# GpSimd applies the first three layer norms in the first phase, in place of VectorE

**Profile.** How to read it: one execution, slowest core, us unless ns; L and a number is a source line. 1 busy time by engine, 2 the same in 40 slices (tenths; PEclk the granted TensorE clock), 3 DMA queues, 4 the chain that set the end, 5 groups by cost and what they waited for, 6 DMA issues and landing times.

```text
span 990.3 us, 14570 instructions; the slowest of 8 cores (984.5 to 990.3 us)
## 1 busy us (share of the span) xinstructions
PE 801.9 (81%) x4051; PEld 344.5 (35%) x4128; DVE 618.1 (62%) x986; ACT 603.9 (61%) x841; POOL 198.1 (20%) x345
## 2 busy tenths in 40 slices
PE   1665686849998699987777799988888889988867
PEld 1221333324443344433323344433333333333323
DVE  5788869877798877989038754465325432552263
ACT  3598654464565645642254366678887888788800
POOL 2003011311103112030023211152223213420010
PEclk9888798979998899999979999999999999999999
DMA  7779545477654759445985214330221021001102
GB/s 186 178 147 202 88 170 86 159 222 154 204 177 128 260 88 228 132 142 184 256 265 196 65 43 150 108 102 7 77 69 52 12 86 64 23 1 43 43 0 86
DMA packets 43006, 120.81 MB, mean 122 GB/s; under 512 B 3504, under 2 KB 22960, under 8 KB 39728
## 3 DMA queue, kind: packets, MB, share of 16 engines
q1 hardware_dynamic: 32528, 105.19, 33.5%
q0 software_dynamic: 10400, 14.68, 10.6%
HBM read 97.32 MB, written 39.32 MB: 138 GB/s over the span
## 4 chain that ended last, share of the span: by engine, by line
PE 51%; DVE 16%; ACT 12%; issue 11%; DMA 5%; POOL 2%; SPq 1%; DVEq 1%; ACTq 0%; POOLq 0%
PE PTR L640 13%; PE PJB L864 9%; PE PKV L633 6%; ACT XNS L1454 4%; PE PJA L640 4%; PE PJA L633 3%; PE PJB L640 3%; PE PJB L633 3%; PE PKV L841 3%; PE PTR L633 3%; PE PJA L841 3%; DMA X<-x 3%; DVE R L979 3%; PE PTR L648 1%; DMA q_s<-R 1%
## 5 line engine op out<-in xcount | busy, mean ns | idle before, releaser
L1454 ACT ACTIVATE XNS<-PKV 128x1024 bf16<-128x1024 f32 x128 | 130.7, 1021 | 54.1 <-PE PKV L841 51.1
L864 PE MATMUL PJB<-XNS,R 128*128 128x512 bf16 (+3 forms) x624 | 144.5, 352 | 10.4 <-DVE X L1157 8.5
L633 PE MATMUL PKV<-R 128*128 128x512 bf16 x508 | 126.6, 404 | 19.0 <-DVE R L957 12.7
L640 PE MATMUL PTR<-RING,XNS 128*128 128x512 bf16 x371 | 96.4, 393 | 18.1 <-DVE XNS L1189 16.8
L596 POOL TENSOR_SCALAR_AFFINE_SELECT XNS<-XNS 128x256 bf16<-128x256 bf16 x128 | 52.1, 419 | 266.1 <-ACT XNS L1454 232.9
L1454 ACT ACTIVATE XNS<-PJA 128x1024 bf16<-128x1024 f32 x96 | 98.1, 1021 | 0.0
L864 PEld LDWEIGHTS PJB<-XNS,R 128*128 128x128 bf16 x640 | 60.4, 99 | 77.7 <-issue 22.2
L633 PEld LDWEIGHTS PKV<-R 128*128 128x128 bf16 x512 | 51.9, 103 | 90.0 <-issue 38.4
L648 PE MATMUL PTR<-IDENTB,LNB 128*128 128x128 bf16 x512 | 43.6, 235 | 48.2 <-DVE LNB L1046 28.6
L841 PE MATMUL PKV<-R 64*128 64x512 bf16 (+1 forms) x320 | 60.1, 371 | 15.0 <-ACT XNS L1454 12.2
L841 PE MATMUL PJA<-R 64*128 64x512 bf16 (+2 forms) x320 | 55.8, 342 | 15.8 <-ACT XNS L1454 11.9
(11 more groups left out here) (132 smaller groups left out, 1406.8 us busy)
## 6 DMA issues: line engine op xcount, KB each, us to landing
X<-x SPq DMA_DIRECT2D x16, 512.0 KB, 11.9
RING<-wsg_s SPq DMA_DIRECT2D x4, 2048.0 KB, 13.2
x_s<-X SPq DMA_DIRECT2D x12, 512.0 KB, 2.9
RING<-woa_s SPq DMA_DIRECT2D x3, 2048.0 KB, 11.1
RING<-wvb_s SPq DMA_DIRECT2D x3, 2048.0 KB, 11.7
RING<-wq_s SPq DMA_DIRECT2D x3, 2048.0 KB, 10.5
RING<-wkb_s SPq DMA_DIRECT2D x3, 2048.0 KB, 9.5
RING<-x_s SPq DMA_DIRECT2D x12, 512.0 KB, 4.4
```

The costliest lines, as they stand in the source:

```text
L633: ins = t_.matmul(out, w[:, i * 1024 + c0:i * 1024 + c0 + 128], src[:, i * 512:i * 512 + 512], start=(i == 0), stop=(i == 7))
L640: ins = t_.matmul(out, src[:, i * 512 + t * 128:i * 512 + t * 128 + 128], w[:, i * 1024 + h * 512:i * 1024 + h * 512 + 512], start=(i == 0 ...
L864: ins = t_.matmul(PO2[h][:, q0:512], VS[kt // 4][:, va + h * 64:va + h * 64 + 128], pb[:, h * 512:h * 512 + nq], start=(i == 0), stop=(i = ...
L1454: s_.activation(pb, ps[:], AF.Exp, scale=0.125).then_inc(a_exp, 1)
```

**Timings so far.**

- time, median of 3 runs: 993.45 us (993.12 to 994.19)
- profiled execution: 991.85 us, span 990.3 us
- spans of the eight cores: 984.5 to 990.3 us
- granted TensorE clock: 0.936 to 0.946
- busy: TensorE, VectorE, ScalarE, GpSimd: 801.9 (81%), 618.1 (62%), 603.9 (61%), 198.1 us (20%)
- chain that ended last, by engine: PE 51%, DVE 16%, ACT 12%, issue 11%, DMA 5%, POOL 2%

**Reference program.**

```python
def _layernorm(x, axis=-1, eps=1e-5):
    m = jnp.mean(x, axis=axis, keepdims=True)
    v = jnp.var(x, axis=axis, keepdims=True)
    return (x - m) / jnp.sqrt(v + eps)

# attn_a: k, v projections; cumulative sums over t of v*rotor and of v*conj(k shifted), turned back
#         by rotor and by k, scaled by 1/sqrt(t+1), gated, added, then @ Wo
# ffn:    einsum('bsi,oi->bso', x, sign(weight))
# attn_b: causal softmax attention of 16 heads over the whole sequence, with Wq, Wk, Wv, Wo and biases
x = x + _L0_attn_a_ref(_layernorm(x), Wk, Wv, Wo, gate, freqs)
x = x + _L0_ffn_ref(_layernorm(x), weight)
x = x + _L0_attn_b_ref(_layernorm(x), Wq, bq, Wk, bk, Wv, bv, Wo, bo)
x = x + _L0_ffn_ref(_layernorm(x), weight)
```

**Patch.**

`apply` moves from VectorE's program to GpSimd's. There it stands inside `ln`, right behind the root of the two tiles: GpSimd normalises tile 2i and 2i+1, and then goes on to the next pair's mean. TensorE's transposes and the loads of x wait on GpSimd's semaphores. The first chunk's first norm and the fourth norm stay on VectorE.

```diff
@@ -273,7 +273,8 @@
         v_ini, v_fb, v_rt, v_rf, v_r5 = sem("v_ini"), sem("v_fb"), sem("v_rt"), sem("v_rf"), sem("v_r5")
         v_fr, v_p = sem("v_fr"), sem("v_p")
         v_wo, v_ff, v_vv = sem("v_wo"), sem("v_ff"), sem("v_vv")
-        v_ap = (sem("v_ap1"), sem("v_ap2"), sem("v_ap3"), sem("v_ap4"))
+        v_ap, v_ap4 = sem("v_ap"), sem("v_ap4")
+        p_ap = (sem("p_ap1"), sem("p_ap2"), sem("p_ap3"))
         v_e, v_bs, v_mv, v_oc, v_nm = sem("v_e"), sem("v_bs"), sem("v_mv"), sem("v_oc"), sem("v_nm")
         a_rot, a_rab, a_wk, a_sg = sem("a_rot"), sem("a_rab"), sem("a_wk"), sem("a_sg")
         a_t, a_v, a_s, a_ab, a_c = sem("a_t"), sem("a_v"), sem("a_s"), sem("a_ab"), sem("a_c")
...
@@ -416,7 +417,7 @@
                 load_w(5 * k - 1)
                 if j < 2:
                     for t in range(4):
-                        s.wait_ge(v_ap[2], j * 4 + t + 1)
+                        s.wait_ge(p_ap[2], j * 4 + t + 1)
                         s.wait_ge(d_x2[t], j * 16 + 16)
                         load_x(j + 2, t)
                 for t in range(4):
...
@@ -511,6 +512,18 @@
                 chained(g.tensor_tensor(t1, t1, t0, ALU.subtract))
                 g.tensor_tensor(r, t1, NHALF[:], ALU.pow).then_inc(p_ln[n], 1)
                 g.wait_ge(p_ln[n], (k - (n == 0)) * 2 + i + 1)
+                for t in (2 * i, 2 * i + 1):
+                    apply(n, k, t)
+
+            def apply(n, k, t):
+
+                i = (n_tr1, n_tr2, n_tr3)[n](k, t)
+                if i >= 2:
+                    g.wait_ge(t_tr, i - 1)
+                o = n * 4 + t
+                g.tensor_scalar(LNB[:, (t % 2) * 1024:(t % 2) * 1024 + 1024], xt(k, t),
+                                LM[:, o:o + 1], LR[:, o:o + 1], ALU.subtract, ALU.mult
+                                ).then_inc(p_ap[n], 1)
 
             def root(q):
 
...
@@ -668,7 +681,10 @@
 
             def tr(n, i, k, t):
 
-                t_.wait_ge(v_ap[n], k * 4 + t + 1)
+                if n == 0 and k == 0:
+                    t_.wait_ge(v_ap, t + 1)
+                else:
+                    t_.wait_ge(p_ap[n], (k - (n == 0)) * 4 + t + 1)
                 if i >= 2:
                     t_.wait_ge(a_tr, i - 1)
                 elif i == 0:
...
@@ -1036,17 +1052,6 @@
                 v.tensor_tensor(AT[:, s * 512:s * 512 + 512], z_[:, 0], z_[:, 1], ALU.add
                                 ).then_inc(v_p, 1)
 
-            def apply(n, k, t):
-
-                i = (n_tr1, n_tr2, n_tr3)[n](k, t)
-                v.wait_ge(p_ln[n], (k - (n == 0)) * 2 + t // 2 + 1)
-                if i >= 2:
-                    v.wait_ge(t_tr, i - 1)
-                o = n * 4 + t
-                v.tensor_scalar(LNB[:, (t % 2) * 1024:(t % 2) * 1024 + 1024], xt(k, t),
-                                LM[:, o:o + 1], LR[:, o:o + 1], ALU.subtract, ALU.mult
-                                ).then_inc(v_ap[n], 1)
-
             def wo_res(j, t):
                 for h in range(2):
                     x = xt(j, t)[:, h * 512:h * 512 + 512]
...
@@ -1121,24 +1126,12 @@
                         elif s in (6, 7):
                             vv_out(j, 2 * s - 12)
                             vv_out(j, 2 * s - 11)
-                    if k < NCH - 1 and s == 7:
-                        apply(0, k + 1, 2)
-                        apply(0, k + 1, 3)
                     sums(k, s)
                     if k > 0:
                         if s == 0:
                             wo_res(j, 0)
                             frac(k, 1)
                             wo_res(j, 1)
-                        elif s in (1, 2):
-                            apply(1, j, 2 * s - 2)
-                            apply(1, j, 2 * s - 1)
-                        elif s in (4, 5):
-                            apply(2, j, 2 * s - 8)
-                            apply(2, j, 2 * s - 7)
-                    if k < NCH - 1 and s == 6:
-                        apply(0, k + 1, 0)
-                        apply(0, k + 1, 1)
                     turned_back(k, s)
                     if k > 0 and s == 0:
                         wo_res(j, 2)
```

More of the change, by code:

```diff
@@ L587, in bo_add @@
                 else:
-                    g.wait_ge(v_ap[3], 8)
+                    g.wait_ge(v_ap4, 8)
                 g.tensor_tensor(xd(i), xd(i), BVO[:], ALU.add).then_inc(p_bo, 1)
@@ L882, in piece_waits @@
                 elif kind == "tr":
-                    t_.wait_ge(v_ap[3], t + 1)
+                    t_.wait_ge(v_ap4, t + 1)
                 elif kind in ("ff", "vv"):
@@ L1106, in _ @@
                     v.wait_ge(t_tr, t - 1)
-                scaled(t, xt(0, t), v_ap[0])
+                scaled(t, xt(0, t), v_ap)
             for b in range(1, 8):
@@ L1174, in apply4 @@
                 v.wait_ge(t_tr if q < 2 else t_e, 40 if q < 2 else e_tr(q - 2) + 1)
-                scaled(q + 4, xt(3, q % 4) if q < 8 else xd(q - 8), v_ap[3])
+                scaled(q + 4, xt(3, q % 4) if q < 8 else xd(q - 8), v_ap4)
             def piece(m):
```

**Outcome.** Slower: a run takes 4.6% more time than it did.

| | before | after |
|---|---|---|
| time, median | 993.45 us (993.12 to 994.19) | 1039.74 us (1039.08 to 1039.92) |
| ratio to before | 1 | 1.0463, 95% interval 1.0443 to 1.0484 |
| spans of the eight cores | 984.5 to 990.3 us | 1030.3 to 1037.5 us |
| granted TensorE clock | 0.936 to 0.946 | 0.917 to 0.924 |

The kernel is 46 us slower, where 6 us faster had been forecast. All ratios compare fast runs alone, those in which no die ran longer than the other at a lower granted clock. The page of the kernel after: busy time of the engines, then the chain that ended last.

The account below looks back on a forecast made before the run. Up to about 465 us no one engine was taken to bound the kernel: chained waits alternate with unbroken TensorE stretches. Relief 16, less turns 6, less collisions 4, made 6 us faster: 987 us predicted, range 974 to 1006 us.

Parts of the forecast that it names:

- VectorE's relief: First phase: 36 normalisations of 0.816 us and 15.8 us of waiting leave VectorE; 16 us gained on the path.
- six pairs of normalisations on the path: Where the chain runs through VectorE: some six pairs at 1.54 us each, 9 us of work gained.
- half of the wait for roots: VectorE's 15.8 us of waiting for GpSimd's roots: about half counted as on the path, 7 us gained.
- The price of the operation: Normalisation on GpSimd: 2.4 us from its nearest operation of this size, 4.8 us a pair in place of 1.54.
- the turns of the chunks: TensorE, with 8.2 us of matmuls against 6 + 4.8 us on GpSimd, waits about 3 us, twice: 6 us lost.
- The second pair's roots: On GpSimd: six operations like the one of 1.15 us, some 6 us in all, queue behind the first pair's normalisations.
- Collisions: VectorE and GpSimd collide: lengthened normalisations and a VectorE held up by them, 4 us lost.
- the strongest way to a slower time: GpSimd holds up VectorE: a quarter of 86 us, 21 us in place of 4, 1005 us; slower overall 0.32.

**Why the prediction was wrong.**

**The main cause.** The change moves the normalisation of a tile from an engine that does it in 0.816 us to one that takes 3.79 us alone and 4.08 us in the mean, on the way from a tile's sums of squares to its transposes, where TensorE waits for the result. The sum by runs, as ratios to the kernel before: with GpSimd's operation cut to 8 columns 0.9791; with that and the long operations added where nobody but GpSimd waits for them 1.0049; the change as made 1.0463. So, added in this order, a freed VectorE with the normalisation nearly free gives 21 us, GpSimd's load (collisions with VectorE, roots that queue) takes 26 us, and the wait for the result takes 41 us: 46 us slower. In the trace TensorE's wait at the transposes of these tiles went from 28.6 us in 7 waits to 80.3 us in 23; with the load in place and no result to wait for it was 28.0 us.

**What VectorE's relief gives: near.** The forecast put it at 16 us, 9 us for six pairs of normalisations on the path and 7 us for half of the wait for roots, since the rest lies beside stretches that TensorE fills. The run with 8 columns gained 21 us. That also holds what comes of a normalisation that takes next to no time, so the agreement is in part luck, and no run shows which six pairs were on the path.

**The price of the operation: a term mis-sized, since the nearest row was not near.** The forecast took 2.4 us from GpSimd's addition of two 128x1024 float32 tiles. The normalisation reads one such tile, applies two operations with a value for each row, and writes bf16; it took 3.79 us. Of the same operation 640 columns took 2.49 us and 8 columns 0.38 us at the shortest, which makes some 3.3 ns a column beside a fixed 0.36 us. The kernel before had no row of this form on GpSimd, and the forecast didn't say what would follow if it were dearer. By the runs the last 384 columns, which made it dearer than forecast, cost 33 us. The Trainium skill, in GPSIMD Engine Reference, section 4.1, calls elementwise operations with one input "roughly line-rate" on this engine; the measurement, 4.6 times VectorE's time for this form, does not agree.

**Where the length counts: the step that failed.** The forecast charged the wait of TensorE at two places only, the turns of the chunks, where the next chunk's first norm is made, 3 us each. With the operation cut to 640 columns, so that it took 2.5 us, the kernel was still 13 us slower than before (9 us by two of the three runs), not 6 us faster. So the price alone doesn't explain the miss: of its 52 us some 33 came with the dearer operation, and some 19 stood there at the forecast's own price. What failed is that the third norm stood in the sum with no wait at all. From the second chunk on, the steps of a chunk hold the second and the third norm of the chunk before it and, at the turn, the first norm of the next one. TensorE's wait at the transposes by norm, in us, added up from the timeline of one core in each run (cores 6, 6, 5 and 7; the middle columns are the kernel after with GpSimd's operation cut to 8 and to 640 of the 1024 columns):

| | before | 8 columns | 640 columns | after |
|---|---|---|---|---|
| first norm, in the first chunk | 8.0 | 0 | 1.0 | 6.7 |
| second norm, three times | 6.1 | 0 | 1.4 | 4.7 |
| third norm, three times | 0.8 | 5.2 | 20.6 | 37.7 |
| first norm, at the two later turns | 13.8 | 16.8 | 18.9 | 31.2 |

At the forecast's price the two later turns grew by 5 us, close to the 6 us forecast; at the true price by 17 us, and there TensorE waited for the first pair, not for the second as the forecast had it. (The second pair's roots, which it put at some 6 us, took 2.5 us at the last turn.) The third norm went from 0.8 to 20.6 us at the forecast's price, and to 37.7 us as made. The second norm hid its longer operation, without any wait in two of its three chunks. The chain is squares, roots, normalisation, transposes, eviction by ScalarE, and each engine takes its work in order: a TensorE stopped at a transpose holds up the products behind it, ScalarE the evictions (its wait for one group of them went from 21.6 to 57.3 us) and then the sines, VectorE the sums (its wait for ScalarE from 16.8 to 80.6 us). The two chunks with three norms lost 17.2 and 18.1 us, and the chunk without the second and third norms lost nothing.

**Collisions: undersized.** The forecast put lengthened operations on both engines at 4 us. With the kernel before and GpSimd's load added for nobody, 13 us were lost; with VectorE freed, 26 us, in which queued roots have a part that the runs don't separate. Why the same load cost twice as much there stays open. On the other side, the strongest way to a slower time that the forecast named was GpSimd's long operations holding up VectorE's for much of their 86 us, a quarter of it, 21 us, on the path. VectorE was not held up for so long: with the load added its busy time rose from 593.2 to 612.6 us, 19 us for 150 us of GpSimd's operations. How much of that lay on the path is not shown, so that the rival may have a part in the 26 us. The time it gave, 1005 us, was too low as well; the way to 1040 us was the wait for the result, which the forecast had on its list with 6 us.

**What to carry to other kernels.**

An operation on a chain between engines is priced by its latency on the new engine, at every place where an in-order engine waits for it, before the relief of the old engine is counted. Price it from a row of the same form (operation, operands, types) on that engine, and if there is none, forecast from twice the nearest row as well (here it was 1.6 times). A freed engine was worth 21 us here, but only with the work gone; moved to an engine nearly five times slower on the same chain, it was lost three times over (67 us from 8 columns to the whole tile).

**What the runs showed of the hardware.**

A small VectorE copy took longer beside GpSimd's normalisation: in the kernel after, 128x2 took 0.94 us at 333.29 us, inside an operation of GpSimd, and 0.14 us at 320.80 us; the copy into LAST grew from 171 ns in the mean before to 353 ns. Between GpSimd's 36 normalisations and VectorE's scans it depended on which began first. The 10 normalisations that began while a scan ran took 3.97 to 5.70 us, the 26 others 3.77 to 4.31 us. Of the 49 scans that began inside a normalisation 46 took 1.20 to 1.29 us, as the scans of the kernel before did (1.20 to 1.29 us), and 3 took 2.05 us. No run sets these pairs up by themselves; they are what the trace of one core holds. The Trainium skill, in SBUF — State Buffer, section "Who interferes with whom", says that whichever of two colliding instructions is first blocks the other for the whole instruction. The lengthened normalisations may be that; the 46 scans begun second were not blocked, so these rows do not agree with it for VectorE's scans.
